# Pair terms summed on GpSimd, mixer products on 32 rows, and another order of events

### What is the reference?

```python
t = jnp.tanh(xxx @ maa_w1).reshape(B, L, 5, -1)          # 5 x 32 ranks
m = jnp.einsum('blfd,fdc->blfc', t, maa_w2)              # the five mixers
xk = xa + sx * (maa_k + mk)                              # likewise w, v, r, g
w = jnp.exp(-jnp.exp(time_decay + jnp.tanh(xw @ decay_w1) @ decay_w2))
r, k, v = xr @ Wr.T, xk @ Wk.T, xv @ Wv.T ; g = jax.nn.silu(xg @ Wg.T)
def step(s, inp):
    k_l, v_l, w_l, r_l = inp
    a = k_l[..., :, None] * v_l[..., None, :]
    out = jnp.einsum('bhs,bhst->bht', r_l, faaaa * a + s)
    return a + w_l[..., None] * s, out
y = (y - gm) * rsqrt(gv + EPS) * gn_w + gn_b             # per head of 16
x = x + y * g @ Wo.T
x = x + sigmoid(xr2 @ fWr.T) * (square(relu(xk2 @ fWk.T)) @ fWv.T)
```

### Which lines change?

The products of the distances 1 to 7, weighed by the values, are added on GpSimd to that of distance 0 in `near_sum` (`gather`, seven additions for a group), and `near` is one product of 256 columns instead of eight of 256 down to 32. The ranks of four mixers lie in one tile of 128 rows and each mixer takes its 32 rows, with a 32-row weight; before, each of the four had a tile of 128 rows with zeros outside its own 32. The ranks need one tanh instead of four. The mixers' events are interleaved by mixer. All event times differ, and the later weights go through slots 4 and 5 for each unit: 29 loads instead of 25. The signals, constants and dispatch that go with it are left out here.

```diff
@@ -545,16 +545,16 @@
 
     a, b, c, d = UNITS
     plan = [(0, (0, W_K), (a, b), None), (1, (0, W_R), (a, b), None), (2, (0, W_V), (a, b), None),
-            (4, (0, W_LK), (a,), None), (5, (0, W_LV), (a,), None),
-            (3, (0, W_G), (a, b), (a, W_LV)), (4, (0, W_O), (a,), (a, W_LK)), (5, (0, W_FK), (a,), (a, W_LV)),
-            (4, (0, W_FR), (a, b), (a, W_O)), (5, (0, W_FV), (a, b), (a, W_FK)),
-            (0, (0, W_O), (b,), (b, W_K)), (1, (0, W_FK), (b,), (b, W_R)),
-            (2, (1, W_K), (c, d), (b, W_V)), (3, (1, W_R), (c, d), (b, W_G)),
-            (0, (1, W_V), (c, d), (b, W_O)), (1, (1, W_G), (c, d), (b, W_FK)),
-            (4, (1, W_O), (c,), (b, W_FR)), (5, (1, W_FK), (c,), (b, W_FV)),
-            (4, (1, W_FR), (c, d), (c, W_O)), (5, (1, W_FV), (c, d), (c, W_FK)),
-            (2, (1, W_O), (d,), (d, W_K)), (3, (1, W_FK), (d,), (d, W_R)),
-            (0, (ITEMS, W_LK), (), (d, W_V)), (1, (ITEMS, W_LQ), (), (d, W_G)), (2, (ITEMS, W_LV), (), (d, W_O))]
+            (4, (0, W_LK), (a,), None), (5, (0, W_LV), (a,), None), (3, (0, W_G), (a, b), (a, W_LV))]
+    before = (a, W_LK), (a, W_LV)
+    for u in UNITS:
+        plan += [(4, (u[0], W_O), (u,), before[0]), (5, (u[0], W_FR), (u,), before[1])]
+        if u == b:
+            plan += [(slot, (1, w), (c, d), (b, w)) for slot, w in enumerate((W_K, W_R, W_V, W_G))]
+        if u == d:
+            plan += [(0, (ITEMS, W_LK), (), (d, W_K)), (1, (ITEMS, W_LQ), (), (d, W_R)), (2, (ITEMS, W_LV), (), (d, W_V))]
+        plan += [(4, (u[0], W_FK), (u,), (u, W_O)), (5, (u[0], W_FV), (u,), (u, W_FR))]
+        before = (u, W_FK), (u, W_FV)
     return plan
 
 
...
@@ -581,33 +581,29 @@
 
 
 def lead_events(u, t, stretch):
-    def mixes(f):
-        return [("mix", u, f, c) for c in range(CT)]
-
     events = norm_events("front", u, 0) + at_pace(5.2, 0.8, [("xx", u, c) for c in range(CT)])
     events += [(8.8, ("lora", u, 0)), (9.2, ("lora", u, 1))]
-    events += at_pace(11.0, 0.7, mixes(DECAY) + mixes(KEY)) + [(16.6, ("rank", u))]
-    events += at_pace(16.7, 0.7, mixes(RECEPT) + mixes(VALUE) + mixes(GATE)) + at_pace(22.8, 0.7, [("decay", u, c) for c in range(CT)])
+    events += at_pace(11.0, 0.8, [("mix", u, f, c) for c in range(CT) for f in (DECAY, KEY, RECEPT)])
+    events += [(20.6, ("rank", u))] + at_pace(20.7, 0.8, [("mix", u, f, c) for c in range(CT) for f in (VALUE, GATE)])
+    events += at_pace(23.2, 1.6, [("decay", u, c) for c in range(CT)])
     return [(t + at * stretch, e) for at, e in events]
 
 
-BEAT = 13.0
-
-
 def scan_events(u, g, t):
 
-    ahead = [(0.00, ("gemm", u, W_K, g)), (0.05, ("gemm", u, W_R, g)), (0.10, ("dist", u, g, 0)), (0.20, ("gemm", u, W_V, g)),
-             (0.16, ("dist", u, g, 1)), (0.30, ("dist", u, g, 2)), (0.32, ("coef", u, g, 0)), (0.34, ("values", u, g)),
-             (0.36, ("dist", u, g, 3)), (0.40, ("dist", u, g, 4)), (0.48, ("near", u, g, 0)), (0.48, ("dist", u, g, 5)),
-             (0.54, ("dist", u, g, 6)), (0.58, ("coef", u, g, 1)), (0.60, ("dist", u, g, 7)), (0.66, ("dist", u, g, 8)),
-             (0.74, ("near", u, g, 1)), (0.76, ("coef", u, g, 2)), (0.80, ("keys", u, g)), (0.82, ("prefix", u, g)),
-             (0.90, ("steps", u, g)), (0.92, ("near", u, g, 2))]
+    beat = BEAT[u]
+    ahead = [(0.00, ("gemm", u, W_K, g)), (0.12, ("gemm", u, W_R, g)), (0.16, ("dist", u, g, 0)), (0.24, ("gemm", u, W_V, g)),
+             (0.20, ("dist", u, g, 1)), (0.26, ("dist", u, g, 2)), (0.34, ("coef", u, g, 0)), (0.36, ("values", u, g)),
+             (0.30, ("dist", u, g, 3)), (0.36, ("dist", u, g, 4)), (0.42, ("dist", u, g, 5)), (0.48, ("gather", u, g, 0)),
+             (0.49, ("dist", u, g, 6)), (0.52, ("coef", u, g, 1)), (0.52, ("dist", u, g, 7)), (0.55, ("dist", u, g, 8)), (0.60, ("gather", u, g, 1)),
+             (0.64, ("coef", u, g, 2)), (0.66, ("keys", u, g)), (0.68, ("prefix", u, g)),
+             (0.72, ("gather", u, g, 2)), (0.74, ("steps", u, g)), (0.88, ("near", u, g))]
     if u[1] == 0:
         ahead.append((0.20, ("bonus", u, g)))
-    after = [(0.00, ("outer", u, g)), (0.08, ("scan", u, g, 0)), (0.14, ("blocks", u, g, 0)), (0.22, ("read", u, g, 0)),
-             (0.18, ("scan", u, g, 1)), (0.24, ("blocks", u, g, 1)), (0.42, ("gemm", u, W_G, g)), (0.36, ("read", u, g, 1)), (0.50, ("squares", u, g)),
-             (0.60, ("gate_w", u, g)), (0.62, ("weigh_y", u, g)), (0.64, ("var", u, g))]
-    return [(t + (at - 1) * BEAT, e) for at, e in ahead] + [(t + at * BEAT, e) for at, e in after]
+    after = [(0.00, ("outer", u, g)), (0.08, ("scan", u, g, 0)), (0.12, ("blocks", u, g, 0)), (0.22, ("read", u, g, 0)),
+             (0.16, ("scan", u, g, 1)), (0.20, ("blocks", u, g, 1)), (0.42, ("gemm", u, W_G, g)), (0.33, ("read", u, g, 1)), (0.45, ("squares", u, g)),
+             (0.55, ("gate_w", u, g)), (0.56, ("weigh_y", u, g)), (0.58, ("var", u, g))]
+    return [(t + (at - 1) * beat, e) for at, e in ahead] + [(t + at * beat, e) for at, e in after]
 
 
 def tail_events(u, t):
@@ -617,31 +613,33 @@
     return events
...
-def back_events(u, t):
+def back_events(u, t, stretch):
     def gemms(w):
         return [("gemm", u, w, m) for m in range(tiles_of(w))]
 
-    events = at_pace(t, 1.7, gemms(W_O)) + norm_events("back", u, t + 3.0)
-    events += at_pace(t + 8.6, 0.8, [("ffn_mix", u, W_FR, c) for c in range(CT)]) + at_pace(t + 11.8, 0.4, [("ffn_mix", u, W_FK, c) for c in range(CT)])
-    events += at_pace(t + 11.5, 1.8, gemms(W_FR)) + at_pace(t + 15.1, 0.9, gemms(W_FK)) + at_pace(t + 19.2, 1.8, gemms(W_FV))
-    return events
-
-
-LEAD_AT = {(0, 0): 0.0, (0, 1): 32.0, (1, 0): 123.0, (1, 1): 171.0}
-STRETCH = {(0, 0): 1.0, (0, 1): 1.4, (1, 0): 1.0, (1, 1): 1.2}
-SCAN_AT = {(0, 0): 33.0, (0, 1): 85.0, (1, 0): 157.0, (1, 1): 209.0}
-TAIL = 9.0
+    events = at_pace(0.0, 4.0, gemms(W_O)) + norm_events("back", u, 8.0)
+    events += at_pace(13.6, 0.8, [("ffn_mix", u, W_FR, c) for c in range(CT)]) + at_pace(16.8, 0.4, [("ffn_mix", u, W_FK, c) for c in range(CT)])
+    events += at_pace(17.0, 4.0, gemms(W_FR)) + at_pace(25.0, 2.0, gemms(W_FK)) + at_pace(34.0, 4.0, gemms(W_FV))
+    return [(t + at * stretch, e) for at, e in events]
+
+
+LEAD_AT = {(0, 0): 0.0, (0, 1): 33.0, (1, 0): 183.0, (1, 1): 285.0}
+LEAD_STRETCH = {(0, 0): 1.0, (0, 1): 1.8, (1, 0): 1.2, (1, 1): 1.4}
+BEAT = {(0, 0): 21.0, (0, 1): 24.0, (1, 0): 21.0, (1, 1): 22.0}
+SCAN_AT = {(0, 0): 42.0, (0, 1): 127.0, (1, 0): 232.0, (1, 1): 339.0}
+BACK_STRETCH = {(0, 0): 1.2, (0, 1): 1.4, (1, 0): 1.6, (1, 1): 1.0}
+TAIL = 10.0
 
 
 def timeline():
 
     events = []
     for u in UNITS:
-        events += lead_events(u, LEAD_AT[u], STRETCH[u])
+        events += lead_events(u, LEAD_AT[u], LEAD_STRETCH[u])
         for g in range(CT):
-            events += scan_events(u, g, SCAN_AT[u] + g * BEAT)
-        end = SCAN_AT[u] + (CT - 0.3) * BEAT
-        events += tail_events(u, end) + back_events(u, end + TAIL)
+            events += scan_events(u, g, SCAN_AT[u] + g * BEAT[u])
+        end = SCAN_AT[u] + (CT - 0.3) * BEAT[u]
+        events += tail_events(u, end) + back_events(u, end + TAIL, BACK_STRETCH[u])
     events += at_pace(6.0, 1.8, [("gemm", FIRST, w, m) for w in (W_LK, W_LV) for m in range(CT)])
     return [e for _, e in sorted(events, key=lambda x: x[0])]
 
...
@@ -727,13 +725,14 @@
         xm = [sb(f"rw_xm{f}", [P, CT, L]) for f in range(NF)]
         xxx, fk, fr, gate = xm[GATE], xm[DECAY], xm[KEY], xm[DECAY]
         xn = sb("rw_xn", [P, HT, C])
-        ranks = sb("rw_ranks", [P, RANKS, HALF])
+        ranks = sb("rw_ranks", [P, HALF])
         receptance = xn
 
         tmd = sb("rw_tmd", [P, HALF])
         S = sb("rw_S", [P, RS * NCH + 1])
         carry = sb("rw_carry", [P, CT, RS])
         pairs = sb("rw_pairs", [P, NDT, L])
+        near_sum = sb("rw_near_sum", [P, HALF])
         keysT = sb("rw_keysT", [P, 2, 2, P])
         values = sb("rw_values", [P, 2, HPT, CH, RS])
...
@@ -849,14 +848,11 @@
                 pe_.matmul(ps[:, bonus:wide], headall[:, :], x[:, bonus:wide], start=True, stop=True).then_inc(sem["ring_mm"], 1)
 
             def near(e):
-                _, u, g, tile = e
-                pe_.wait_ge(sem["ring_dve"], counts("ring_dve", "coef", u, g, tile))
-                if tile == 0 and earlier(u, g, 2):
+                _, u, g = e
+                pe_.wait_ge(sem["gathered"], counts("gathered", u, g, NDT - 1))
+                if earlier(u, g, 2):
                     pe_.wait_ge(sem["y_taken"], counts("y_taken", *earlier(u, g, 2)))
-                for d in DIST_TILES[tile]:
-                    mm = pe_.matmul(quarters(y_bank(u, g))[:, :, d * NCH:], centre[:, :],
-                                    near_columns(pairs[:, tile, :], d), start=d == 0, stop=False)
-                mm.then_inc(sem["near_mm"], 1)
+                pe_.matmul(y_bank(u, g), centre[:, :], near_sum[:, :], start=True, stop=False).then_inc(sem["near_mm"], 1)
...
@@ -970,11 +966,10 @@
                 _, u, f, c = e
```

(62 more changed lines are left out.)

### Where does the old version spend its time?

How to read it: one execution, slowest core, us unless ns; L and a number is a source line. 1 busy time by engine, 2 the same in 40 slices (tenths; PEclk the granted TensorE clock), 3 DMA queues, 4 the chain that set the end, 5 groups by cost and what they waited for, 6 DMA issues and landing times. The chain is left out here.

```text
span 1134.5 us, 22318 instructions; the slowest of 8 cores (1122.3 to 1134.5 us)
## 1 busy us (share of the span) xinstructions
PE 929.9 (82%) x9004; PEld 617.7 (54%) x9004; DVE 514.1 (45%) x1265; ACT 405.4 (36%) x945; POOL 269.5 (24%) x501
## 2 busy tenths in 40 slices
PE   5789899359889998887979899897758776667898
PEld 2455554125568776565547677675534434334487
DVE  2588886502246455135432455532331415445442
ACT  1498885111232342223132234231121214345342
POOL 0111000402445534133343545342112220000000
PEclk9899999769699999887889899988868888688999
DMA  7470000340300001141103000102120344421120
GB/s 198 89 171 24 1 2 1 94 166 5 107 2 2 3 3 39 38 147 39 38 1 101 13 2 2 39 3 80 71 75 1 103 157 131 155 70 65 64 75 38
DMA packets 19862, 68.47 MB, mean 60 GB/s; under 512 B 3280, under 2 KB 8144, under 8 KB 14544
## 3 DMA queue, kind: packets, MB, share of 16 engines
q1 hardware_dynamic: 18752, 63.09, 17.9%
q10 hardware_dynamic: 1008, 3.95, 1.3%
HBM read 59.30 MB, written 7.73 MB: 59 GB/s over the span
## 5 line engine op out<-in xcount | busy, mean ns | idle before, releaser
L966 PE MATMUL psum<-rw_xm,weights 128*128 128x256 f32 x480 | 122.9, 405 | 2.4 <-POOL rw_xm L1492 1.8
L966 PEld LDWEIGHTS psum<-rw_xm,weights 128*128 128x128 f32 x480 | 93.8, 201 | 21.7 <-issue 8.9
L455 ACT ACTIVATE l_p<-l_nz,l_nmax 128x512 f32<-128x512 f32 x128 | 91.5, 718 | 29.6 <-DVE l_nmax L400 29.2
L273 PE MATMUL psum<-ident,l_p 128*128 128x128 f32 x512 | 81.2, 283 | 15.1 <-ACT l_pT L447 13.7
L273 PEld LDWEIGHTS psum<-ident,l_p 128*128 128x128 f32 x512 | 60.8, 143 | 54.4 <-ACT l_pT L447 33.4
L400 DVE CUSTOM_DVE_ANT_0 l_nz<-psum,l_mask 128x512 f32<-128x512 f32 x128 | 82.8, 684 | 5.4 <-PE psum L282 4.9
L1214 DVE SCALAR_TENSOR_TENSOR rw_xm<-psum,rw_vec,rw_sx 128x256 f32<-128x256 f32 x80 | 37.6, 479 | 96.2 <-PE psum L982 95.7
L1463 POOL TENSOR_TENSOR rw_pairs<-rw_recept,rw_key 128x256 f32<-128x256 f32 (+7 forms) x128 | 64.9, 510 | 52.1 <-ACT rw_recept L1373 44.6
L1492 POOL TENSOR_TENSOR rw_xm<-rw_xm,rw_xa 128x256 f32<-128x256 f32 x64 | 47.5, 749 | 124.1 <-DVE rw_xm L1214 123.9
L1057 DVE TENSOR_TENSOR rw_pairs<-psum,rw_value 128x256 f32<-128x256 f32 (+7 forms) x128 | 31.7, 299 | 69.4 <-PE psum L849 69.1
L1288 ACT ACTIVATE rw_values<-psum,in_chunk 128x256 f32<-128x256 f32 x128 | 48.4, 489 | 39.6 <-PE psum L873 39.6
(11 more groups left out here) (236 smaller groups left out, 1717.0 us busy)
## 6 DMA issues: line engine op xcount, KB each, us to landing
weights<-in_rw_w SPq DMA_DIRECT2D x17, 1024.0 KB, 7.0
k_parts<-l_parts SPq DMA_DIRECT2D x8, 512.0 KB, 5.9
l_stack<-k_parts SPq DMA_DIRECT2D x16, 256.0 KB
l_m<-in_l_m SPq DMA_DIRECT2D x4, 1024.0 KB, 13.6
l_m<-in_l_m SPq DMA_DIRECT2D x8, 512.0 KB, 3.4
of_context<-in_rw_w SPq DMA_DIRECT2D x3, 1024.0 KB, 5.9
weights<-in_l_wk SPq DMA_DIRECT2D x2, 1024.0 KB, 14.1
weights<-in_l_wv SPq DMA_DIRECT2D x2, 1024.0 KB, 13.2
```

What stands on the lines that cost most here:

```text
L273: mm = pe_.transpose(ps[:, lt * P:(lt + 1) * P], pr[:, n % (3 * LT), s * P:(s + 1) * P], ident[:, :])
L455: act_.activation(pr[:, n % (3 * LT), :], nz[:, n % 3, :], ACT.Exp, scale=-1.0, bias=nmax[:, n:n + 1], accum_out=den[:, n:n + 1]).then_inc ...
L966: mm = pe_.matmul(ps[:, 0:HALF], weight[:, k, m * P:(m + 1) * P], x[:, k, of_half], **ends)
```

### What were the times without the change?

| | before |
|---|---|
| device time, two runs, us | 1139.26 and 1162.79 |
| median, us | 1151.03 |
| the profiled execution's own time, us | 1135.94 |
| its span on the slowest core, us | 1134.5 |
| spans of the eight cores, us | 1122.3 to 1134.5 |
| PE busy | 929.9 us, 82% |
| DVE busy | 514.1 us, 45% |
| ACT busy | 405.4 us, 36% |
| POOL busy | 269.5 us, 24% |
| DMA | 68.47 MB |

### What did the forecast say?

The prediction took TensorE to bound the kernel where the change acts. Its terms, 39 + 13 - 3 = 49 us, taken from the faster run of 1139 us, gave about 1090 us, range 1050 to 1128.

### What happened to the run time?

Slower: a run takes 4.1% more time than it did.

The change made the kernel slower. Over 11 runs the median is 1184.14 us (1178.89 to 1243.82), against 1138.44 us for the kernel before over 10 runs; the ratio is 1.0407, with a 95% interval of 1.0361 to 1.0454. The profiled run took 1180.97 us, with core spans of 1167.2 to 1179.5 us.

A forecast was written before the change was run, and what follows sets the result against it.

The forecast's parts named there:

- That TensorE sets the pace, so that what leaves its queue shortens the span: RWKV part: TensorE busy 39.06 of 40 us in a dense stretch, 31.21 between units, so removed work should shorten the span.
- The eight centred products become one: 39 us: Centred products of each group: 3.0 us become about 0.55 us, some 2.45 us less for each of 16 groups, 39 us.
- The additions on GpSimd are off the path, since it has 18 of 40 us free: Seven GpSimd additions a group, 112 at about 0.5 us, add 56 us in free time of the dense stretch, costing nothing.
- The mixers on 32 rows save 13 us, as products in different row groups overlap: 80 mixer products, about 52 us: overlap side by side could save up to 25 us; half counted, 13 us.
- The order fills gaps, counted as nothing: Between units of the RWKV part: new event order should fill some of 9 us in 40; nothing counted.
- Four more weight loads bring some 3 us of new waits: Weight loads: four more, the last two of a unit waiting for its own earlier products; some 3 us of new waits.
- The other side, 4 us more of waits for each of 16 groups, 1154 us: Longer GpSimd chain and other order make TensorE wait 64 us more, ending at about 1154 us; chance of slower 0.08.

### Why was the prediction wrong?

The prediction was 1090 us, faster by 49 us; the kernel became slower, 1184.1 after 1138.4 us, ratio 1.0407 (1.0361 to 1.0454). The main cause: TensorE, the busiest engine in the two RWKV layers, was relieved of 37.2 us of work there (the prediction counted 52), but got 43.8 us more idle time and 37.8 us more loss at the lower level of its clock (1.2 instead of 2.4 GHz). These are means over eight cores and sum to the 44.3 us by which the part grew. The mean granted clock of the part fell from 0.89 to 0.81 (slowest core of each). Two parts of the change bring it about: the GpSimd sum (alone, ratio 1.0182) and the 32-row mixers (alone, 1.0141). Both in the old order give 1.0370, nearly all of the loss. Each of the two was also undone alone in the kernel after, on a chip that granted some cores a third level of 0.81 for stretches; on its cores that were not at 0.81 in the part, that part was about 15 of those 44.3 us shorter either time.

- *That TensorE sets the pace, so that what leaves its queue shortens the span.* This is the step that failed. With the sum moved to GpSimd and nothing else changed, 29.3 us of work left TensorE, and the kernel became slower, ratio 1.0182: idle time grew by 34.0 us and the loss at the lower clock by 10.4 us. And 192 products without use, put ahead of the centred products in the kernel after, added 43.9 us of work and left the time as it was: 1183.6 beside 1181.7 us on the same chip. Their cost was taken from idle time (24.3 us) and from the loss at the lower clock (21.3 us). So work that leaves beside such waits need not shorten anything. What the eight centred products would have given had they left without the sum on GpSimd was not tried. The prediction took durations at the full clock and no term for a change of the clock.
- *The eight centred products become one: 39 us.* Right in kind, a quarter to a third too large. With the sum alone the work fell by 29.3 us, and putting the eight back into the kernel after gave 31.7 us.
- *The additions on GpSimd are off the path, since it has 18 of 40 us free.* Wrong, and the largest mistake by waits. Free time says nothing about the moment at which a result is due. With the sum alone TensorE waited 20.5 us for the sum (7.3 us for VectorE at that place before) and 19.7 us for the products of distances that GpSimd now reached later (7.2 us before), and its idle time in the part rose by 34.0 us. In the kernel after, with the new order, the first of these waits is 21.8 us and the second 3.0 us. One case there shows how: a residual addition of 1.26 us stood first in GpSimd's queue, six dependent additions took 3.01 us, and TensorE stood for 4.54 us.
- *The mixers on 32 rows save 13 us, as products in different row groups overlap.* The overlap is real: three took 0.71 us together, as long as one. But where a mixer stands alone between products of 128 rows, it costs more on 32 rows: 933 instead of 647 ns from the last product before it to the first after it. The prediction took it that fewer rows alone save nothing; they cost time, which does not show in the 0.69 us that it read for a product on 32 rows, but in the step to the next product. With the 32-row mixers alone, in the old order, this made 8.0 us more work; with the new order, which puts mixers of different rows side by side, the work of the kernel after is 6.7 us less than with 128-row mixers. The Trainium skill, "TensorEngine Tiling (Array Packing)", section "Key Properties", says that changing the tiling mode drains TensorE; the 286 ns fit that, though no run here shows the drain apart.
- *No word on what thin products do to the clock.* With the 32-row mixers alone, TensorE was busy for 19.7 of 20 us, many of its products on 32 or 64 rows, and then fell to the lower level for 7 us; the kernel before kept 1.00 through the same work. Seven of eight cores fell at that place, and none before. Over the part this made the loss at the lower level 5.3 us larger. In the kernel after it is more: with 128-row mixers put back the loss went from 94.0 to 73.3 us. That chip also granted 0.81 for stretches, which took 16.4 us, but two of its cores were never at 0.81, and there the loss was 68.5 us and the part 14.5 us shorter in spite of 10.0 us more work. That few rows bring the clock down rests on these two comparisons; the time lost at each change of rows came with them and was not tried apart.
- *The order fills gaps, counted as nothing.* By itself the new order with its weight slots, without the sum and the 32-row mixers, costs: ratio 1.0200 (1.0167 to 1.0234), with 17.4 us more idle time. Beside the other two parts it adds little: 1.0370 with the old order and 1.0407 with the new, intervals that overlap. There it has 13.8 us less work, as mixers stand side by side, 13.1 us more idle time and 7.4 us more loss at 0.5. So the costs of the three do not add up; which of the order's waits go away in company was not tried.
- *Four more weight loads bring some 3 us of new waits.* They brought none: TensorE waited 10.3 us for weight loads in the part before, and in the kernel after none of its waits there is for one. That gain is inside the idle time, which rose all the same.
- *The other side, 4 us more of waits for each of 16 groups, 1154 us.* The direction was right, and the place for a part: the wait ahead of the centred product grew from 7.3 to 21.8 us. The idle time rose by 43.8 us, less than the 64 us of that sentence, and the 37.8 us more at the lower clock stand in no term of it.

The Trainium skill, "TensorE: Matmul & The Clock Gate", section "What's actually happening", describes a monitor that sets the engine's clock by how busy it has lately been. The granted clock of 0.85 with the filler and 0.81 without it agrees. Busy time alone does not tell the falls apart, as the one behind the 32-row mixers came after 19.7 of 20 us busy. By that rule taking work from a queue that has waits in it can cost clock, and this would have been a rival of its own in the prediction.

### What carries over to other kernels?

Split the pacing engine's time into work, idle time and loss at the lower clock before pricing a removal; if the stretch has waits and a clock below 1.00, work taken away there may buy nothing, and a filler in front of the waits tells this in one run. Moving work to an engine with free time is priced by when its result is due and by what stands in its queue, not by its busy share. Put products on few rows side by side with others of the same tile size; alone among products of 128 rows they cost more here than full ones.

### What did the runs show of the hardware that was not expected?

A product of 32 rows between products of 128 rows costs 286 ns more than one of 128 rows (933 and 647 ns, 32 cases each); the recorded length of the product (0.69 us) does not show it, the start of the next one does.

The clock can fall behind a stretch nearly without gaps: 19.7 of 20 us busy, then 7 us at 0.51, where products on 32 rows had replaced those on 128 rows. Seven of the eight cores fell at this place.

Useless products on 128 rows ahead of a wait raised the mean granted clock of the part from 0.81 to 0.85 and cost nothing in time (1183.6 beside 1181.7 us, ratios with intervals that overlap).

The granted clock of some traces has a third level, 0.81, beside 0.5 and 1.0. In the first run of the kernel with the filler, on core 0 (the windows of that stretch):

```profile
379.00:415.00 36.00, 30.81 (x598) 25.04 (x586) 14.88 (x47) 13.49 (x34) 21.62 (x46) 0.81 0.01 2
```

There a projection product of 256 columns took 443 ns in the mean, after 386 ns at 1.00; from the start of one to the start of the next most often passed 263 ns, at 1.00 216 ns. The level came for up to 61 us at a time. The Trainium skill, "TensorE: Matmul & The Clock Gate", section "Seeing it yourself", tells of a current limit that holds a die at 13/16 (81.2%) under dense matmuls on three or more cores. The level agrees, its reach does not: in that run cores 2 and 3 were never granted 0.81, while cores 0 and 1 of the same die were for 132 and 128 us. On another chip no core running the same kernel was granted it. The cause of it was not tried here.
